# Two graph layers in one kernel: reordering the last slots of layer 1 and the first loads of layer 2

## The diff under test

TensorE computes class 24's keys ahead of the last group of layer 1's sums, and its queries right behind them. Class 25's keys and values are computed in two halves in two banks, each added and stored by itself. VectorE and ScalarE follow that order, and VectorE's second part of class 24's queries is split off. SyncE loads the queries of group 1 after the location rows of group 1, and the skip rows of the first three classes one group later.

```diff
 (SyncE, store_slot)
-                sp.wait_ge(S["sl_kv"], k + 1)
-                q(kv_tab[rows, :], KVO[0:PH, k % 2, :]).then_inc(kv_st[k % 2], 16)
-                q(kv_tab[rest, :], KVO[PH:PN, k % 2, :]).then_inc(kv_st[k % 2], 16)
+                for part in ([slice(0, 2 * D)] if k < NC - 1 else [slice(0, D), slice(D, 2 * D)]):
+                    sp.wait_ge(S["sl_kv"], k + 1 + part.start // D)
+                    q(kv_tab[rows, part], KVO[0:PH, k % 2, part]).then_inc(kv_st[k % 2], 16)
+                    q(kv_tab[rest, part], KVO[PH:PN, k % 2, part]).then_inc(kv_st[k % 2], 16)
 (SyncE, between the layers)
             load_queries(0)
-            load_queries(1)
...
-            for par in range(2):
-                sp.wait_ge(ux_st[par], 16 * len(range(par, NC, 2)))
-            for k in range(3):
-                load_ux(k)
             for c in range(C + 5):
...
                 if c + 1 < C:
                     load_tiles(c + 1, 1)
+                if c == 0:
+                    load_queries(1)
+                if c == 1:
+                    for par in range(2):
+                        sp.wait_ge(ux_st[par], 16 * len(range(par, NC, 2)))
+                    for k in range(3):
+                        load_ux(k)
 (GpSimd and ScalarE wait for the stores: 32 more on the semaphore of class 25)
 (ScalarE, the last slots)
+            slot_query_bits(NC - 2)
             slot_rows(NC - 1)
             slot_rows_across(NC - 1)
-            slot_query_bits(NC - 2)
             slot_query_bits(NC - 1)
 (VectorE; slot_queries ends after QR, slot_queries_left does the third part of Q3)
             slot_xb(NC - 2)
+            slot_keys(NC - 2)
             adds_a(C - 1, cls)
-            slot_keys(NC - 2)
+            slot_queries(NC - 2)
             slot_x2(NC - 1)
             slot_scale(NC - 1)
-            slot_queries(NC - 2)
+            slot_queries_left(NC - 2)
             slot_xb(NC - 1)
-            slot_keys(NC - 1)
+            ge(dve, kv_st[(NC - 1) % 2], 32 * ((NC - 1) // 2))
+            for part in range(2):
+                dve.wait_ge(S["sl_qmp"], 2 * NC - 1 + part)
+                V.tensor_tensor(KVO[:, (NC - 1) % 2, part * D:(part + 1) * D], bank(6 - part)[:, 0:D],
+                                row_kv[:, part * D:(part + 1) * D], ALU.add).then_inc(S["sl_kv"], 1)
             slot_queries(NC - 1)
+            slot_queries_left(NC - 1)
 (TensorE)
             slot_rows_across(NC - 2)
+            slot_keys(NC - 2)
             sums0(C - 1, 3)
-            slot_keys(NC - 2)
+            slot_queries(NC - 2)
             slot_sum_across(NC - 1)
             slot_layer(NC - 1)
-            slot_queries(NC - 2)
             slot_rows_across(NC - 1)
-            slot_keys(NC - 1)
+            pe.wait_ge(S["sl_ht"], NC)
+            ge(pe, S["sl_kv"], NC - 1)
+            for part in range(2):
+                for b in range(2):
+                    last = mm(bank(6 - part)[:, 0:D], HST[:, b * P:(b + 1) * P],
+                              WKV[:, b, part * D:(part + 1) * D], start=(b == 0), stop=(b == 1))
+                last.then_inc(S["sl_qmp"], 1)
             slot_queries(NC - 1)
```

More of the change, by code:

```diff
@@ L552, in _ @@
             for par in range(2):
-                count = 32 * len(range(par, NC, 2))
+                count = 32 * (len(range(par, NC, 2)) + (1 if par == (NC - 1) % 2 else 0))
                 pool.wait_ge(kv_st[par], count)
@@ L773, in _ @@
             for par in range(2):
-                act.wait_ge(kv_st[par], 32 * len(range(par, NC, 2)))
+                act.wait_ge(kv_st[par], 32 * (len(range(par, NC, 2)) + (1 if par == (NC - 1) % 2 else 0)))
             for c in range(-1, 5):
@@ L1098, in slot_queries @@
                 par = k % 2
-                dve.wait_ge(S["sl_qmp"], 2 * (k + 1))
+                dve.wait_ge(S["sl_qmp"], 2 * (k + 1) + (1 if k == NC - 1 else 0))
                 ge(dve, S["sl_bits"], 2 * k)
@@ L1106, in slot_queries, with slot_queries_left @@
                 V.tensor_tensor(QR, QF, Q3[:, par, 0:D], ALU.subtract).then_inc(S["sl_left"], 1)
+            def slot_queries_left(k):
+                par = k % 2
                 dve.wait_ge(S["sl_left"], 2 * k + 1)
@@ L1184, in _ @@
                     slot_queries(k - 1)
+                    slot_queries_left(k - 1)
                 if k >= 0:
@@ L1212, in _ @@
             slot_queries(NC - 3)
+            slot_queries_left(NC - 3)
             slot_xb(NC - 2)
+            slot_keys(NC - 2)
             adds_a(C - 1, cls)
-            slot_keys(NC - 2)
+            slot_queries(NC - 2)
             slot_x2(NC - 1)
             slot_scale(NC - 1)
-            slot_queries(NC - 2)
+            slot_queries_left(NC - 2)
             slot_xb(NC - 1)
-            slot_keys(NC - 1)
+            ge(dve, kv_st[(NC - 1) % 2], 32 * ((NC - 1) // 2))
[3 more added lines that the diff above has]
+                                row_kv[:, part * D:(part + 1) * D], ALU.add).then_inc(S["sl_kv"], 1)
             slot_queries(NC - 1)
+            slot_queries_left(NC - 1)
             def products(c, u):
```

## The computation

```python
h = relu(layernorm(x))
x = x + segment_sum((h @ W)[src] * edge_weight[:, None], dst) + b          # layer 1
h = relu(layernorm(x))
q, k, v = h @ Wq + bq, h @ Wk + bk, h @ Wv + bv                            # layer 2, 8 heads of 32
logits = sum(q[dst] * k[src]) / sqrt(32); alpha = softmax over the edges of each dst
sa = (segment_sum(v[src] * alpha) + h @ Wskip + bskip) @ Wo + bo
n = layernorm(h + sa) * g1 + be1
x = x + layernorm(n + relu(n @ W1 + b1) @ W2 + b2) * g2 + be2
```

## Baseline

| | before |
|---|---|
| median of 3 runs | 1261.45 us (1257.55 to 1263.83) |
| profiled execution: time, span | 1261.08 us, 1259.3 us |
| TensorE busy, whole span | 1058.0 us (84%) |
| VectorE, GpSimd, ScalarE busy | 876.8, 854.8, 567.2 us |

### Profiler output for the unedited kernel

One profiled execution on the slowest core, in us unless ns is written; L12 is line 12 of the kernel. 1 busy time (PEld: TensorE's weight loads), 2 busy tenths in 40 slices (PEclk: granted clock), 3 DMA queues, 4 the chain that ended last, 5 costly groups with the idle time before them and its releaser, 6 DMA issues. The chain is left out here.

```text
span 1259.3 us, 22174 instructions
## 1 busy us (share of the span) xinstructions
PE 1058.0 (84%) x5367; PEld 793.1 (63%) x5367; DVE 876.8 (70%) x2351; ACT 567.2 (45%) x1525; POOL 854.8 (68%) x885
## 2 busy tenths in 40 slices
PE   0249878787878878784688999999999999999998
PEld 0137545454555545452456888888888888888877
DVE  7718644444454444432789999999999999999972
ACT  4100111111111111113365777777777777777763
POOL 2577777777777777773777777767767767767700
PEclk9769987878878787888788999999999999999999
DMA  8473564545455454544987787877787787887610
GB/s 250 130 223 100 159 175 135 158 133 157 143 146 151 137 157 133 158 140 154 310 255 227 241 249 231 242 251 233 242 252 231 239 255 233 237 252 238 209 31 26
DMA packets 119150, 240.01 MB, mean 191 GB/s; under 512 B 22306, under 2 KB 69059, under 8 KB 119032
## 3 DMA queue, kind: packets, MB, share of 16 engines
q0 software_dynamic: 53504, 164.28, 44.6%
q1 hardware_dynamic: 65528, 74.31, 18.6%
HBM read 213.32 MB, written 25.19 MB: 189 GB/s over the span
## 5 line engine op out<-in xcount | busy, mean ns | idle before, releaser
L566 POOL DMA_INDIRECT gather_region<-kv_tab,src_e x416 | 430.8, 1036 | 184.3 <-issue 113.3
L536 POOL DMA_INDIRECT gather_region<-h_tab,src_e x416 | 399.0, 959 | 135.7 <-issue 85.9
L1645 PE MATMUL ps<-gather_region,wide_region 128*128 128x256 f32 x832 | 270.6, 472 | 88.1 <-DMA gather_region<-h_tab,src_e 85.2
L1645 PEld LDWEIGHTS ps<-gather_region,wide_region 128*128 128x128 f32 x832 | 184.3, 235 | 168.1 <-issue 142.2
L1857 PE MATMUL ps<-wide_region,slot_region 128*128 128x264 f32 x832 | 209.0, 398 | 3.5 <-ACT slot_region L680 1.3
L1782 PE MATMUL ps<-final_region,slot_region 128*128 x1248 | 173.2, 283 | 25.4 <-DMA final_region<-q_tab 13.7
L1857 PEld LDWEIGHTS ps<-wide_region,slot_region 128*128 128x128 f32 x832 | 152.0, 192 | 33.0 <-issue 9.2
L1782 PEld LDWEIGHTS ps<-final_region,slot_region 128*128 128x128 bf16 x1248 | 122.1, 99 | 63.2 <-issue 34.8
L1231 DVE TENSOR_TENSOR wide_region<-gather_region,ps 128x512 f32<-128x512 f32 x208 | 138.8, 676 | 19.9 <-PE ps L1782 13.0
L1238 DVE TENSOR_REDUCE logits<-wide_region 128x16 f32<-128x512 f32 x208 | 137.2, 669 | 1.0
L676 ACT ACTIVATE wide_region<-iota_j,loc_e 128x128 f32<-128x128 f32 x416 | 132.2, 396 | 0.0
(11 more groups left out here) (293 smaller groups left out, 1246.2 us busy)
## 6 DMA issues: line engine op xcount, KB each, us to landing
final_region<-q_tab SPq DMA_DIRECT2D x78, 192.0 KB, 4.2
final_region<-loc_lin SPq DMA_DIRECT2D x104, 128.0 KB, 5.0
gather_region<-h_tab,src_e POOLq DMA_INDIRECT x416, 2.8
gather_region<-kv_tab,src_e POOLq DMA_INDIRECT x416, 4.2
ux_tab<-slot_region SPq DMA_DIRECT2D x25, 256.0 KB, 2.8
slot_region<-ux_tab SPq DMA_DIRECT2D x25, 256.0 KB, 5.1
kv_tab<-slot_region SPq DMA_DIRECT2D x25, 224.0 KB
q_tab<-slot_region SPq DMA_DIRECT2D x25, 192.0 KB, 2.8
```

What stands on the lines that cost most here:

```text
L536: pool.indirect_dma_start(G0[:, par * CT + j, :], None, h0_tab, bass.IndirectOffsetOnAxis(src_e[:, t:t + 1], 0)).then_inc(landed[(par * CT ...
L566: pool.indirect_dma_start(KV[:, par * CT + j, :], None, kv_tab, bass.IndirectOffsetOnAxis(src_e[:, t:t + 1], 0)).then_inc(landed[(par * CT ...
L1645: mm(one(sums_a(par), r[t]), A0[:, par, j, :], G0[:, par * CT + j, :], start=False, stop=True, skip_group_check=True).then_inc(S["l0_mm"], 1)
```

## On the chip

About level: a run takes 0.18% more time than it did.

The changed kernel took 1263.42 us (median of 22 runs, 1261.48 to 1267.22) against 1261.0 us for the kernel before (22 runs). The ratio is 1.0018, with a 95% interval of 1.0011 to 1.0024: about 2.3 us slower. It is small, but it is outside the noise, outside the forecast range of 1253.5 to 1262.5 us, and on the other side of what was forecast.

The account below looks back on a forecast made before the run. TensorE bounds the steady part from 700 us; before that, the fill waits for keys and values, queries, then gather-held VectorE. Overlapping gains, taken as 0.8 + 2.0, about 3 us, gave 1258.4 us, range 1253.5 to 1262.5.

Parts of the forecast that it names:

- moving class 24's keys frees TensorE about 0.5 us sooner, mostly if the clock holds: End of layer 1: class 24's keys fill TensorE's 2.16 us idle before the last sums; next transposes about 0.5 us sooner.
- splitting class 25's keys and values gives 0.3 us: End of layer 1: halves overlap one half of a 0.69 us addition with matmuls and halve the second, about 0.3 us.
- the two together let the first gather start 0.8 us sooner: Where the layers meet: the first gather goes out perhaps 0.8 us earlier, for two more stores.
- the first queries come 1 to 2 us sooner with 1.3 MB taken out of their way: Start of layer 2: 1.3 MB of loads leave a crowded transfer stretch, bringing the first query rows 1 to 2 us sooner.
- VectorE's waits for gathers shrink by half, about 2 us: Fill of layer 2: deferring loads cuts about half of the 4.4 us in which VectorE waited for gathers.
- the prediction's own counter-case: Fill, 612 to 625 us: deferred loads land late or crowd gathers; a 4 us stall outweighs the gains, about 1265 us.
- what is gained at the start of layer 2 comes off the end one for one: From 700 us TensorE is busy 199 of 200 us, so moving layer 2's start forward moves the end equally.

## Afterwards

### Why the prediction was wrong

The forecast was 3 us faster, 1258.4 us; the change is 2.3 us slower. The main cause, judged by what it gives back when it alone is taken away, is that moving class 24's queries emptied the place where they had kept TensorE at work. TensorE idled 2.55 us (0.83 before) while class 25 was normalised, and its granted clock fell from 1.00 to 0.50, that is from 2.4 to 1.2 GHz. Class 25's keys and values then took 3.78 us, not 1.98, right on the path to the first gather. With two unread matmuls put in that gap and nothing else changed, the clock stayed at 1.00, the 3.78 us became 2.00, and the ratio to the kernel before fell from 1.0018 to 1.0001; without the later loads the same two matmuls took it from 1.0014 to 0.9988.

The second cause is the later loads, and it is not shown to be smaller. Moved alone, with the old slots, they made the kernel 2.0 us slower; the new slots with the old loads made it 1.8 us slower. Each of these figures is known to about 1.4 us, so the runs rank neither above the other, nor do they say why the two together lose 2.3 us and not the sum. In its trace the changed kernel is 0.84 us later at the first gather and loses another 2.4 us from there to the first output store (132.4 us and not 130.0).

- **Step: moving class 24's keys frees TensorE about 0.5 us sooner, mostly if the clock holds.** Right against the trace that it was read from: the transposes of class 25 start 2.35 us after the end of the last sums (571.48 to 573.83) and not 2.84 (572.91 to 575.75), 0.49 us sooner. But it is the clock that makes the difference, and not the move. In the kernel with only the loads later, the last sums waited 0.29 us for a gather and not 2.16. Class 24's keys, in their old place, took 1.88 us and not 3.20, and the transposes started 2.34 us after the sums as well.
- **Step: splitting class 25's keys and values gives 0.3 us.** A little better than that. Where the clock held on both sides, the next transposes start 7.04 or 7.05 us after the last sums with the old slots and with the new ones; the first gather follows at 13.53 us with the old slots and at 13.03 and 13.06 us with the new ones, 0.5 us sooner.
- **Step: the two together let the first gather start 0.8 us sooner.** This is the step that failed; it held only with the clock kept. Counted from the end of the last sums, the gap-filled kernels need 13.03 and 13.06 us against 13.96 before, 0.9 us sooner. As written, the change needs 14.80, 0.8 us later. So the mechanism was worth its forecast against this trace, and the clock took 1.75 us from it. The forecast followed where the queries went and did not ask what they leave behind. Before, their 1.88 us filled the wait for the normalisation, off the path in time but not in effect.
- **What the clock does here.** TensorE stood idle from 575.98 to 578.53 us, and the profile shows 0.50 from 578 to 582 us. The Trainium skill, "TensorE: Matmul & The Clock Gate", section "HAM oscillation — how this bites in real kernels", describes such a fall after a wait, with the next burst starting cold. The trace agrees, 0.50 against 1.00; there the wait is for a DMA, here it was for two other engines.
- **Step: the first queries come 1 to 2 us sooner with 1.3 MB taken out of their way.** Wrong. From the first query load's issue to the first product on VectorE it took 8.10 us before (592.23 to 600.33) and 7.88 after (593.10 to 600.98). Over the traces of these two kernels and of six variants of them it was 7.8 to 9.6 us with the queries of group 1 later and 8.1 to 8.6 us with them early. Nor were 1.3 MB out of the way: the queries of group 1 went out at 596.50, 3.40 us behind the first ones and before these had been used (599.31), so only the three skip-row loads of 256 KB had left. And the first issue itself came later, since the last query store went out 16.84 us after the last sums and not 14.66.
- **Step: VectorE's waits for gathers shrink by half, about 2 us.** Wrong: from 598 to 660 us they grew from 4.4 to 5.6 us. At first they did shrink. At 608 to 611 us two waits of 1.56 and 1.32 us became one of 0.28, and the first product of group 1 came 25.35 us after the first gather, not 26.81. Then the three skip-row loads went out at 622.19, gathers issued from 622 to 632 us took 6.8 us to land and not 4.8, and VectorE waited 3.95 us. This crowding was the prediction's own counter-case; it occurred, but it made group 1's last product 1.5 us later, not 4. The four kernels with the skip rows late use group 1's last gather 45.9 to 46.6 us after the first one, the four with them early 44.3 to 44.9.
- **Why the gathers share with those loads.** The Trainium skill, "DMA: Bandwidth & Descriptors", section "Queues, rings and completion order", says that each DMA engine takes turns between the queue rows that have work. The longer landing times of the gathers, 6.8 us against 4.8, agree with it. So do the other traces: of the gathers issued 35 to 45 us after the first one, the median landed in 6.6 to 7.0 us in the four kernels with the skip rows late, and in 4.8 to 5.1 us in the four with them early.
- **Which of the two moved loads costs the time.** The later loads alone made the kernel 1.0016 (1.0006 to 1.0027). In the three pairs that differ only by both loads (with the old slots, with the new ones, and with the gap filled) the ratios differ by 0.0016, 0.0004 and 0.0013, about 1.4 us in the mean. Neither load moved by itself shows a cost: the skip rows in the kernel before gave 1.0003 (0.9994 to 1.0012), the queries of group 1 on top of the new slots 1.0010 against 1.0014. The traces say the same. From the first gather to the first output store it took 131.8 to 132.6 us in the three kernels with both loads later, 130.8 us with only the queries later, 130.9 us with only the skip rows later, and 130.0 to 131.2 us in the three with neither. From that store to the end every kernel took 542.1 to 542.4 us, so the 1.7 us that the pair loses in the mean reach the end in full. Why the two together cost what neither costs alone stays open, and each trace is a single execution.
- **Step: what is gained at the start of layer 2 comes off the end one for one.** Right from the first output store on (542.1 to 542.4 us in all eight kernels), but the start of the products is not the start that counts. With the slots alone reordered, the first product of layer 2 came 31.60 us after the last sums, 4.2 us later than before (27.42), and yet the kernel lost only 1.8 us. Its first gather was 0.85 us later than before, and the first output store came 130.5 us after that gather (130.0 before): most of the products' delay was made up while layer 2 filled.

### What to carry to other kernels

Before moving an operation off one place, look at what its engine does there afterwards: work that fills a wait may be what keeps TensorE's clock up for the critical work behind it. A move that frees an engine for 0.5 us can cost 1.8 us when the gap behind it grows from 0.83 to 2.55 us. Loads that are taken from one crowded stretch go into another; look up which gathers are in flight where they land before counting the gain.

### What the runs showed that was not expected

The clock of TensorE is worth placing idle-looking work for: 1.88 us of matmuls whose result nobody reads made the kernel 0.0026 of its time, about 3 us, faster with the old loads, and 0.0017 with the new ones. The traces show 1.75 us of it on the way to the first gather and, with the new loads, 2.61 us on the way to the last query store (16.84 to 14.23). By the first output store 1.1 us of it are left with the old loads and 1.6 us with the new ones; what the timed runs show beyond that is within their intervals, and its place is not known.

The kernel before has a clock fall of its own, and it varies from run to run. In the three kernels that keep the old slots: when the last sums had waited 2.16 or 2.60 us for a gather, class 24's keys took 3.20 and 3.62 us, and the first gather came 13.96 and 14.56 us after the sums; the clock was 0.50 from 572 to 574 us in both. When they waited only 0.29 us, the keys took 1.88 us and the gather came after 13.53 us. So the 0.9 us by which the new order, its gap filled, brings the first gather forward would be 0.5 or 1.5 us against the other two traces. With those keys ahead of the sums, this figure was the same within 0.03 us in all traces of a kind: 14.80, 14.81 and 14.81 without the unread matmuls, 13.03 and 13.06 with them.
